# Turning the exponents by head group in a cross-attention loop, and moving the last key's energies into the loop's end

## What was changed

`turn` and its copy `evac_turned` now take a head group g of both batches, where they took two head groups of one batch. Head groups 0, 1 and 2 are turned in their own step (after the keys, after the values, and after group 1), and group 3 in the next one. Each waits for two more activations than the one before. DVE copies groups 3 and 0 and 1 in a row, then turns the context of p+3, then copies group 2; the destination in `PT` is now two runs of 256 elements. `last_energies` is split into halves that stand in steps 62 and 63, in the place of the keys that these steps do not make, and the four additions that read its result come before DVE's part of step 64 in place of after it. A semaphore of the next stage is merged with another (left out below). The arithmetic is the same.

```diff
@@ -1070,17 +1069,15 @@
                                   KS[rows, k % 2, cols], start=False)
                 last.then_inc(pe_s, 1)
 
-            def turn(i, r, c):
+            def turn(i, r, g):
                 p, k, t = pair(i, r)
-
-                half, e = c % 2, c // 2
-                b = 2 * (k % 2) + e
-                pe.wait_ge(act_exp, 8 * p + (4 * half + e + 3))
-                wait_reuse(pe, ev_t, 4 * p + (e + 1 if half else e - 1))
-                for w in range(2):
+                pe.wait_ge(act_exp, 8 * p + (2 * g + 2))
+                wait_reuse(pe, ev_t, 4 * p + g - 1)
+                for e in range(2):
                     for j in range(KC):
-                        col = (w * KC + j) * P
-                        last = tr(psum[1 if e else 7][:, col:col + P], PR[:, b, 2 * half + w, j * P:(j + 1) * P])
+                        col = (e * KC + j) * P
+                        last = tr(psum[1 if g % 2 else 7][:, col:col + P],
+                                  PR[:, 2 * (k % 2) + e, g, j * P:(j + 1) * P])
                 last.then_inc(pe_t, 1)
 
             def attend(i, r):
@@ -1097,11 +1094,12 @@
                                       PT[:, k % 2, e, g, j * P:(j + 1) * P], start=(j == 0), stop=(j == KC - 1))
                     last.then_inc(pe_o, 1)
 
-            def last_energies():
-
-                pe.wait_ge(klb_ok, 1)
-                pe.wait_ge(ev_k, NP)
-                for t in range(NT):
+            def last_energies(half):
+
+                if half == 0:
+                    pe.wait_ge(klb_ok, 1)
+                    pe.wait_ge(ev_k, NP)
+                for t in range(half * NT // 2, (half + 1) * NT // 2):
                     for b in range(BT):
                         n = t * BT + b
                         last = mm(psum[0][32 * b:32 * b + 32, 16 * t:16 * t + 16], QT[:, n * SQ:(n + 1) * SQ],
@@ -1111,19 +1109,23 @@
             def step(i, r):
                 p, k, t = pair(i, r)
                 start = isinstance(p, int)
-                if not (start and p >= NP):
+                now = not (start and p >= NP)
+                if now:
                     energies(i, r)
                 if not (start and p < 2):
                     attend(i, r - 2)
                 if not (start and not 1 <= p <= NP):
-                    turn(i, r - 1, 1)
                     turn(i, r - 1, 3)
                 if not (start and p + 2 >= NP):
                     keys(i, r + 2)
+                elif now:
+                    last_energies(p + 2 - NP)
+                if now:
+                    turn(i, r, 0)
                 if not (start and p + 1 >= NP):
                     values(i, r + 1)
-                if not (start and p >= NP):
-                    turn(i, r, 0)
+                if now:
+                    turn(i, r, 1)
                     turn(i, r, 2)
 
             for u in range(NT // 4 + 1):
@@ -1146,7 +1148,6 @@
             pe.wait_ge(vl_ok, 1)
             pe.wait_ge(klt_ok, 1)
             step_range(pe, step)
-            last_energies()
             step(NP // 4, 0)
 
 
@@ -1539,20 +1540,16 @@
                 half = slice((k % 2) * 2 * P, (k % 2) * 2 * P + 2 * P)
                 V.tensor_copy(OC[:, (k // 2) % 2, half], psum[6][:, half]).then_inc(ev_o, 1)
 
-            def evac_turned(i, r, c):
+            def evac_turned(i, r, g):
                 p, k, t = pair(i, r)
-                half, e = c % 2, c // 2
-                dve.wait_ge(pe_t, 4 * p + (3 + e if half else 1 + e))
-                if not half:
-                    wait_reuse(dve, pe_o, 2 * p - 2)
-                V.tensor_copy(PT[:, k % 2, e, 2 * half:2 * half + 2, :].rearrange("p g k -> p (g k)"),
-                              psum[1 if e else 7]).then_inc(ev_t, 1)
+                dve.wait_ge(pe_t, 4 * p + (g + 1))
+                V.tensor_copy(PT[:, k % 2, :, g, :], psum[1 if g % 2 else 7].rearrange("p (e k) -> p e k", e=2))\
+                    .then_inc(ev_t, 1)
 
             def step(i, r):
                 p, k, t = pair(i, r)
                 start = isinstance(p, int)
                 last = start and p >= NP
-                later = not (start and p < 1)
                 if not last:
                     key_minimum(i, r, 0)
                     key_minimum(i, r, 1)
@@ -1561,13 +1558,14 @@
                 if not last:
                     key_minimum(i, r, 2)
                     key_minimum(i, r, 3)
-                if later:
-                    evac_turned(i, r - 1, 1)
+                if not (start and p < 1):
                     evac_turned(i, r - 1, 3)
+                if not last:
+                    evac_turned(i, r, 0)
+                    evac_turned(i, r, 1)
                 if not (start and p + 3 >= NP):
                     turn_context(i, r + 3)
                 if not last:
-                    evac_turned(i, r, 0)
                     evac_turned(i, r, 2)
 
             dve.wait_ge(pe_vl, 1)
@@ -1576,12 +1574,8 @@
             V.tensor_scalar(KLT[:, :], psum[5][:, 0:P], bias[:, 1:2], None, ALU.add).then_inc(klt_ok, 1)
             turn_context(0, 2)
             step_range(dve, step)
-            step(NP // 4, 0)
-
-
-            dve.wait_ge(pe_el, 1)
+            dve.wait_ge(pe_el, 2)
             dve.wait_ge(mlb_ok, 1)
-            stat = EB[:, :, 0:NT * 2 * NG].rearrange("p k (i s g) -> p k i s g", i=NT, s=2)
             for k in range(4):
                 V.tensor_tensor(ELAST[:, k, :, :],
                                 psum[0].rearrange("p (i g k) -> p k i g", i=NT, g=NG)[:, k],
@@ -1589,6 +1583,10 @@
                                 ALU.add).then_inc(dve_c, 1)
             chain[0] += 4
             dve.wait_ge(dve_c, chain[0])
+            step(NP // 4, 0)
+
+
+            stat = EB[:, :, 0:NT * 2 * NG].rearrange("p k (i s g) -> p k i s g", i=NT, s=2)
             dve.wait_ge(pe_stat, 1)
             for k in range(4):
                 V.tensor_tensor(MIN[:, k, :, :], stat[:, k, :, 1, :], ELAST[:, k, :, :], ALU.min).then_inc(dve_c, 1)
```

More of the change, by code:

```diff
@@ L402, in perceiver_block @@
         lg_pe = sem("lg_pe")
-        lg_w = sem("lg_w")
         t_act = sem("t_act")
@@ L696, in _ @@
             act.wait_ge(lg_pe, 1)
-            nc.scalar.activation(WO[:, 0:E], psum[5][:, 0:E], ACT.Copy).then_inc(lg_w, 1)
+            nc.scalar.activation(WO[:, 0:E], psum[5][:, 0:E], ACT.Copy).then_inc(lg_wo, 1)
             def centre(t, j):
@@ L1201, in _ @@
             mm(psum[5][:, 0:E], SO[:, 0, :], wgc[:, :]).then_inc(lg_pe, 1)
-            pe.wait_ge(lg_w, 1)
+            pe.wait_ge(lg_wo, 2)
             pe.wait_ge(wqk_ok, 9 + NG)
```

## What the kernel has to compute

```python
def _L0_xattn_ref(query, key, value, mask, Wq, bq, Wk, bk, Wv, bv, Wo, bo):
    Q = _split_heads(query, Wq, bq)          # (128, 16, 32, 8)
    K = _split_heads(key, Wk, bk)            # (128, 16, 257, 8)
    V = _split_heads(value, Wv, bv)
    energy = jnp.einsum('bhqd,bhkd->bhqk', Q, K) * scale
    m = mask[:, None, :, :]
    energy = jnp.where(m == 0, jnp.asarray(-1000000000.0, dtype=energy.dtype), energy)
    attn = jax.nn.softmax(energy, axis=-1)
    out = jnp.einsum('bhqk,bhkd->bhqd', attn, V)
    ...
    return out @ Wo + bo

x = x + _L0_xattn_ref(_layernorm(x, axis=-1), ctx_1024, ctx_1024, mask_BxSxS2_ik1, ...)
x = x + _L0_attn_ref(_layernorm(x, axis=-1), ...)
x = x + _L0_ffn_ref(_layernorm(x, axis=-1), ...)
```

## The kernel as it stood

| what | value |
|---|---|
| time, median of 3 runs | 750.86 us (750.43 to 750.96) |
| profiled execution: its own time | 749.82 us |
| profiled execution: span | 747.9 us |
| granted PE clock, mean | 0.961 |
| PE busy | 679.7 us, 91% |
| PEld busy | 532.1 us, 71% |
| DVE busy | 620.3 us, 83% |
| ACT busy | 468.9 us, 63% |
| POOL busy | 416.8 us, 56% |
| from 50 us to 450 us: PE, DVE, ACT busy | 386.45, 364.88, 298.13 us |

### One profiled run, no edit

The page is one execution under the profiler, slowest core; times in us unless marked ns, Lnnn a source line. Parts: engine busy times, 40 slices in busy tenths (PEclk is TensorE's granted clock), DMA queues, the critical chain, the costliest instruction groups (busy, mean ns, idle before and its releaser), DMA issues.

```text
span 747.9 us, 29152 instructions
## 1 busy us (share of the span) xinstructions
PE 679.7 (91%) x9915; PEld 532.1 (71%) x9915; DVE 620.3 (83%) x1462; ACT 468.9 (63%) x1499; POOL 416.8 (56%) x439
## 2 busy tenths in 40 slices
PE   3889999999999999999999857699999849999994
PEld 2467777777777777777777646477777638888894
DVE  6489999999999999999999847598888856779484
ACT  2688777777777777777777714355555444545552
POOL 4776554645545454545455239477777748307375
PEclk9999999999999999999999979699999958999998
DMA  7444444444444444444447136000000020002621
GB/s 174 95 88 89 94 89 94 88 85 89 90 94 91 85 84 84 85 85 85 84 84 133 26 105 202 1 4 4 3 0 1 4 71 1 1 1 101 219 91 40
DMA packets 186526, 55.05 MB, mean 74 GB/s; under 512 B 146708, under 2 KB 184856, under 8 KB 186466
## 3 DMA queue, kind: packets, MB, share of 16 engines
q1 hardware_dynamic: 183344, 49.88, 31.1%
q0 software_dynamic: 1824, 3.96, 1.5%
q10 hardware_dynamic: 1298, 0.40, 0.3%
HBM read 44.51 MB, written 8.83 MB: 71 GB/s over the span
## 4 chain that ended last, share of the span: by engine, by line
PE 68%; ACT 10%; DVE 8%; issue 7%; POOL 4%; ACTq 1%; DMA 1%; DVEq 0%; POOLq 0%
PE bank L484 28%; PE energy L484 23%; PE bank L487 17%; ACT PR L632 8%; DVE STAT L1531 3%; POOL SX L923 1%; ACTq L632 1%; POOL TQ L915 1%; POOL xn L814 1%; DMA X<-in_x 1%; DVE stats L1488 1%; PE energy L487 1%; POOL COEF L908 0%; POOL out L1006 0%; DVE SX L1672 0%
## 5 line engine op out<-in xcount | busy, mean ns | idle before, releaser
L632 ACT ACTIVATE PR<-energy,STAT 128x256 f32<-128x256 f32 x512 | 234.3, 483 | 87.0 <-DVE STAT L1531 87.0
L1531 DVE TENSOR_REDUCE STAT<-energy 128x512 f32 (+1 forms) x256 | 164.2, 684 | 28.0 <-PE energy L484 28.0
L1548 DVE COPY PT<-bank 128x512 f32<-128x512 f32 x256 | 161.6, 669 | 1.4 <-PE bank L487 1.3
L487 PE MATMUL bank<-ident,PR 128*128 128x128 f32 x1024 | 152.2, 282 | 4.8 <-ACT PR L632 3.2
L487 PEld LDWEIGHTS bank<-ident,PR 128*128 128x128 f32 x1024 | 109.2, 141 | 35.4 <-issue 25.6
L820 POOL TENSOR_TENSOR QB<-QT,headmask 128x512 f32<-128x512 f32 x32 | 33.2, 1039 | 166.0 <-PE energy L484 100.6
L632 ACT ACTIVATION_READ_ACCUMULATOR PR<-energy,STAT (+1 forms) x512 | 110.5, 216 | 0.0
L827 POOL TENSOR_SCALAR MZ<-MK 128x512 bf16<-128x512 int32 x64 | 94.2, 1487 | 5.4 <-DMA MK<-in_mask_BxSxS_ik 5.4
L484 PEld LDWEIGHTS bank<-wv_s,CT 128*128 128x128 f32 x512 | 67.1, 191 | 30.1 <-issue 30.1
L484 PE MATMUL bank<-PT,VT 128*32 128x128 f32 x2048 | 69.9, 278 | 0.1
L484 PEld LDWEIGHTS bank<-PT,VT 128*32 128x32 f32 x2048 | 52.6, 110 | 21.2 <-DVE PT L1548 21.2
(11 more groups left out here) (265 smaller groups left out, 1291.1 us busy)
## 6 DMA issues: line engine op xcount, KB each, us to landing
CX<-in_ctx SPq DMA_DIRECT2D x512, 32.0 KB, 2.5
MK<-in_mask_BxSxS_ik SPq DMA_DIRECT2D x128, 128.0 KB
rows_in<-fill SPq DMA_DIRECT2D x1, 3483.0 KB, 18.6
X<-in_x SPq DMA_DIRECT2D x4, 512.0 KB, 7.3
VLT<-v_last SPq DMA_DIRECT2D x4, 512.0 KB, 9.4
PAY<-rows_in SPq DMA_DIRECT2D x2, 903.0 KB, 7.0
PAY<-X SPq DMA_DIRECT2D x1, 1280.0 KB, 6.8
w_s<-in_L_ffn_W SPq DMA_DIRECT2D x1, 1024.0 KB, 5.4
```

Of the source, the lines that this page charges most:

```text
L487: return nc.tensor.transpose(o, i, ident[0:n, 0:n])
L632: nc.scalar.activation(PR[:, b, g, :], EB[:, g, e * KEYS:(e + 1) * KEYS], ACT.Exp, bias=STAT[:, bass.ds(t, 1), b, 1, g:g + 1].rearrange("p ...
L1531: V.tensor_reduce(STAT[:, bass.ds(t, 1), b:b + 2, 1, g:g + 1].rearrange("p a b g -> p (a b g)"), EB[:, g, :].rearrange("p (e k) -> p e k", ...
L1548: V.tensor_copy(PT[:, k % 2, e, 2 * half:2 * half + 2, :].rearrange("p g k -> p (g k)"), psum[1 if e else 7]).then_inc(ev_t, 1)
```

## Expected

The prediction took PE, DVE and ACT as all close to the limit in the loop, with a step's path through DVE. Its terms, -6 us behind the loop and +1 us in it, gave -5 us: 745.5 us, range 741 to 751.

## Timing with the edit

Run time went down by 1.0%.

The changed kernel takes 743.02 us (median of 4 runs, 741.22 to 743.73) against 750.64 us for the kernel before (median of 4 runs, 750.13 to 750.96). The ratio is 0.9895, with a 95% interval of 0.9878 to 0.9911: 7.6 us less. 745.5 us was forecast, with a range of 741 to 751.

A forecast was written before the change was run, and what follows sets the result against it.

The forecast's parts named there:

- 4.5 us of TensorE's time: Behind the loop: the 257th key's energies hold PE from 428.98 to 433.46, a time the change would remove.
- 0.9 us of additions: Behind the loop: additions after the 257th key's energies take 0.87 us before the merge's minima and would go.
- a slow stretch: Behind the loop: PE's slow stretch after the stall, of which perhaps some would go; no size of its own.
- 0.5 us given back: Steps 62 and 63: energies take the place of the keys, costing about 0.5 us, more if the stall moves along.
- The stall: Among the 257th key's energies behind the loop: PE stands still 1.95 us; it might move along into steps 62 and 63.
- this path: Each loop step: through DVE's four minima, output copy and two copies of turned exponents, ending 4.01 us after the first minimum.
- -6 behind the loop: After the loop: 4.5 + 0.9 us and perhaps some slow stretch removed, less 0.5 us: about 6 us gained.
- The loop term: In each of 64 steps: the late group-1 copy uses up DVE's free time, 0 to 0.05 us more, about +1 us.
- The other side: In the loop: late group-1 copy delays each minimum 0.15 us, costing 10 us, about 755 us; slower by over 0.2%: 0.12.

## Looking back

### Why the prediction was right, and where a term was off

**The main cause.** Most of the gain lies behind the loop, as forecast: the 257th key's energies went from behind the loop into its last two steps. With that move alone, and the additions that go with it, the kernel took 745.65 us against 751.07. In the traces the time from the masks of step 62 (counted from 0) to the merge's first minimum is 15.63 us in the changed kernel, where it was 21.72. The forecast had about 6 us for it: 4.5 us of TensorE's time, 0.9 us of additions, by its sum some 1 us of a slow stretch, less 0.5 us given back. By the times it is 5.4 us (4.2 to 7.7), so the sum was right, but not all its parts were. With the additions put back behind VectorE's last steps the minima moved from 15.63 to 16.01 us, 0.38 us, or up to 0.65 where a smaller stall in that trace is allowed for: not 0.9. What is given back is 0.29 us, the length of step 62 (6.34 against 6.05 us), and 0.53 us with the old order of the turns. And 1.2 to 1.4 us of the 21.72 us belong to a stretch at a lower granted clock (1.00, then a mean of 0.58). It did not come in every execution: the kernel before with only a 0.20 us copy added to each step had none, and took 20.50 us there.

**The stall.** I feared that the 1.95 us stall would move along with the energies. In the profile of the changed kernel 0.46 us of it are left, and none in the trace with only the energies moved. In six traces TensorE stood still after 179 to 184 matrix multiplies in a row (183 with an attend between two halves, where it lasted 1.66 us), and in the loop's last steps it pauses before it gets so far. Why it comes is open: no run here shows it, and the 0.46 us, after 65 of them, does not fit the count.

**The term that failed.** The forecast had the loop's new order cost up to 0.05 us a step, +1 us in all, because VectorE's copy of group 1 comes late and uses up its idle time ahead of the next minimum. The loop became 0.04 us a step faster, 2.0 us in all: four steps went from 24.81 to 24.65 us, and the turns alone, with the energies left behind the loop, gave 748.45 us against 751.07. The copy does come late: VectorE now waits 0.21 us for it (0.1 was forecast), and its idle time before the minimum, 0.46 us in the step shown, is gone. But it is done just in time. The first minimum starts 1.46 us after the masks in both kernels, so used-up idle time cost nothing. With a spare copy of 0.19 us in front of VectorE's last copy, which moved that copy by 0.11 us, the changed kernel still took 24.67 us for four steps and 743.18 us.

**What the loop gained.** A step of the changed loop is the chain from masks to minimum to the eight activations to the next masks. Three of these links are the same in both kernels. The fourth, from the end of the last activation to the next masks, fell from 0.093 to 0.055 us in the mean, and that is the whole gain. Before, TensorE's last turn held the masks up in every second step. The forecast said that the new order keeps this path, because the last turn waits again for the second copy behind the minima. It does wait for that copy, but the turns of groups 1 and 2 follow each other without a gap in TensorE's weight loads (0.95 us for both), and they are done when the last exponent is. The margin is small: with 0.2 us put in front of that copy, four steps took 0.50 us longer in the old order and 0.34 us longer in the new one. It needs three of four turns in their own step: with two and two, also by head group, four steps took 24.79 us.

**What it adds up to.** Forecast: -6 behind the loop and +1 in it. Measured by each part alone: -5.4 and -2.6 us. The loop term is off by 3.6 us and in sign, the other by 0.6 us the other way; so 743.02 us came where 745.5 us was forecast (750.86 less 5 is 745.9). The range held because the wrong term is the small one.

**The other side.** A slower kernel needed VectorE's late copy to push each minimum by 0.15 us. The price was sound: in the changed kernel with a spare copy that took 0.46 us in every second step, the minimum of those steps came 0.26 us late, and they took 0.24 us longer. What did not happen is the push.

**What stays open.** That the masks wait for the last exponent in the changed loop is read from the times of 48 steps, in which they follow it by 0.05 to 0.07 us. That the missing gap between the last two turns is what brings it about was argued from weight loads and from two single runs, not shown by a run that gives back only this.

### What to carry to other kernels

Work that stands alone behind a loop is paid nearly in full; look for steps at the loop's end where the same engine has a place left empty, here about 1 us of keys that each of the last two steps does not make. When an engine's idle time vanishes in a new order, that is no cost yet: measure whether its next instruction starts later than before, counted from what that instruction waits for. Cut a step into the links of its chain and compare each link between the two kernels; the one that changed names the cause. A small spare instruction in front of a suspect then shows how much room there is, if one reads from the trace by how much it moved its neighbours. A spare instruction must not take a resource that its neighbours do not take.

### What the runs showed of the hardware

A copy of 64 columns from SBUF to SBUF on VectorE took 8.08 us beside an 8.84 us addition of GpSimd, and 0.17 us where GpSimd left it alone; the same 64 columns read from PSUM took 0.18 to 0.22 us in every step. TensorE stood still for 1.66 to 2.22 us after 179 to 184 matrix multiplies in a row, in all six traces that have such a row. The granted clock around this stall differed from one execution to the next: an attend of 32 matrix multiplies behind it lasted 1.08 us in three traces and 1.83 to 1.92 us in three others, and in one of these the clock had fallen to 0.50 before the stall.
